# Attention scores of two heads in the two halves of the TensorE array, with one maximum over two PSUM banks

### What is the reference?

```python
xn = layernorm(x)                              # (8, 512, 256)
q = lora_linear(xn, Wq, bq, Aq, Bq); k = xn @ Wk.T + bk; v = lora_linear(xn, Wv, bv, Av, Bv)
# 16 heads of 16 channels
weights = softmax(einsum('bhqd,bhkd->bhqk', q, k) / 4)
attn = einsum('bhqk,bhkd->bhqd', weights, v).reshape(B, T, C) @ Wo.T + bo
# 8 experts, the best 2 of each token: silu(x wg) * (x wu), then wd, weighted
out = x + attn + moe(xn)
```

### What does the change do?

The four heads of a unit are now held as two pairs. The even heads lie on partitions 0 to 49, the odd heads on partitions 64 to 113; each half holds three products of the parts (48 rows) and, for the transposed score, two rows with the maximum. `score_pair` issues one matmul for each half, into two PSUM banks, with one signal; `maxima` reduces both banks in one instruction. In a step, TensorE now gets a transposed score, half a value product, a transposed score, a pair of plain scores and then the side work. The stack is half as long, so `wgu_lo` has memory of its own; the rows of ones are set once, and all stacks are loaded before the experts end.

```diff
@@ -25,8 +25,10 @@
 STEPS = 2 * TT
 EPS = 1e-5
 LORA_SCALE = 4.0
-ZROW = 96
-KROWS = 98
+HP = HG // 2
+NP = HP * TT
+SROWS = 48
+TROWS = 50
 REG_TILES = NTOK // P + 1
 REG = REG_TILES * P
 SLOT_TILES = 2 * NTOK // P + E
@@ -178,17 +180,17 @@
         pad_i = sb("pad_i", [P, E], I32)
         zero_rows = sb("zero_rows", [P, C])
-        stack = sb("stack", [P, G, 2, HG * T], F32R)
+        stack = sb("stack", [P, G, 2, HP * T], F32R)
+        wgu_lo = sb("wgu_lo", [P, E, CC, 2 * C], F32R)
         v_st = sb("v_st", [P, TT, C])
         v_aug = sb("v_aug", [P, G, TT, HG, 32])
         with nc.sbuf_tensor("wd_lo", [P, E, CC, C], F32R) as wd_lo:
             pass
         probs = sb("probs", [P, 2, HG * T])
-        wgu_lo = stack[:, 2:4, :, :].rearrange("p g a n -> p (g a n)").rearrange("p (e k n) -> p e k n", e=E, k=CC)
         staged = v_aug[:, :, :, :, :].rearrange("p g t h d -> p (g t h d)")
         staged_gu = staged[:, 0:CC * 2 * C].rearrange("p (k n) -> p k n", k=CC)
         staged_d = staged[:, CC * 2 * C:CC * 3 * C].rearrange("p (k n) -> p k n", k=CC)
-        nmax = sb("nmax", [P, 2, NS])
+        nmax = sb("nmax", [P, 2, 2, NP])
         nmax_hi = sb("nmax_hi", [NS, P], F32R)
         nmax_lo = sb("nmax_lo", [NS, P], F32R)
@@ -322,13 +323,12 @@
             for s in range(8 * turns + 2, SLOT_TILES + 1):
                 step(s, s // 2, s)
-        def tiles_ahead(kind, g, i, q):
-            n = 2 * i + q
+        def pairs_ahead(kind, g, i):
             if kind != "first" or g > 0:
-                return [(2, n)]
-            return [(1 + m // NS, m % NS) for m in (2 * n, 2 * n + 1)]
+                return [(2, i)]
+            return [(1 + m // NP, m % NP) for m in (2 * i, 2 * i + 1)]
         def batches(eng, body):
             body(0, "first")
@@ -357,20 +357,24 @@
             def load_stack(a, g):
-                cols, hs = bass.ds(a * T, T), slice(HG * g, HG * g + HG)
-                q_pair = qk_scr[0, hs, :, :, cols].rearrange("h l d n -> (l d) h n")
-                k_pair = qk_scr[1, hs, :, :, cols].rearrange("h l d n -> (l d) h n")
-                k_hi, k_lo = (qk_scr[1, hs, p, :, cols].rearrange("h d n -> d h n") for p in (0, 1))
-                for row, j, src in ((0, 0, q_pair), (32, 0, q_pair), (0, 1, k_pair), (32, 1, k_lo), (48, 1, k_hi)):
-                    dst = stack[row:row + src.shape[0], g, j, :].bitcast(F32).rearrange("p (h n) -> p h n", h=HG)
-                    sp.dma_start(dst, src).then_inc(stack_in[g], 16)
+                cols = bass.ds(a * T, T)
+                for r in range(2):
+                    hs = slice(HG * g + r, HG * g + HG, 2)
+                    q_pair = qk_scr[0, hs, :, :, cols].rearrange("h l d n -> (l d) h n")
+                    k_pair = qk_scr[1, hs, :, :, cols].rearrange("h l d n -> (l d) h n")
+                    q_hi, k_hi = (qk_scr[c, hs, 0, :, cols].rearrange("h d n -> d h n") for c in (0, 1))
+                    for row, j, src in ((0, 0, q_pair), (32, 0, q_hi), (16, 1, k_pair), (0, 1, k_hi)):
+                        row += 64 * r
+                        dst = stack[row:row + src.shape[0], g, j, :].bitcast(F32).rearrange("p (h n) -> p h n", h=HP)
+                        sp.dma_start(dst, src).then_inc(stack_in[g], 16)
             def load_max(b, g, freed):
                 sp.wait_ge(misc_free, freed)
-                for row, src in ((ZROW, nmax_hi), (ZROW + 1, nmax_lo)):
-                    sp.dma_start(stack[row:row + 1, g, 0, :].bitcast(F32).rearrange("p (r q) -> p r q", r=NS),
-                                 src[:, :].bitcast(F32)).then_inc(max_in[g], 16)
+                for r in range(2):
+                    for row, src in ((64 * r + SROWS, nmax_hi), (64 * r + SROWS + 1, nmax_lo)):
+                        sp.dma_start(stack[row:row + 1, g, 0, :].bitcast(F32).rearrange("p (k q) -> p k q", k=NP),
+                                     src[NP * r:NP * r + NP, :].bitcast(F32)).then_inc(max_in[g], 16)
             load_x(0, 0)
             sp.dma_start(consts[:, :], cst).then_inc(w_in, 16)
@@ -393,11 +397,6 @@
             sp.wait_ge(zeroed, 1)
             for k in range(SPARE_TILES):
                 sp.dma_start(xg_scr[E * REG + k * P:E * REG + (k + 1) * P, :], zero_rows[:, :]).then_inc(spare_out, 16)
-            def fixed_rows(g, signal):
-                for rows, j in ((slice(64, ZROW), slice(0, 2)), (slice(ZROW, KROWS), slice(1, 2))):
-                    sp.dma_start(stack[rows, g, j, :].bitcast(F32), stack[rows, 0, j, :].bitcast(F32)).then_inc(signal, 16)
             def load_table():
@@ -458,20 +457,14 @@
                     load_xg(s + 5, c + 5)
                 if c == -2:
                     load_max(0, 0, 1)
-                if c == 1:
-                    fixed_rows(1, first_rows_in)
-                if c == SLOT_TILES - 1:
-                    sp.wait_ge(gu_full, SLOT_TILES)
-                    for g in LO_SLOTS:
-                        fixed_rows(g, rows_in)
-                        load_stack(0, g)
                 if c >= 1:
                     sp.wait_ge(y_done, s)
                     sp.dma_start(yg_scr[bass.ds(P * s - P, P), :], yt[:, (c - 1) % 2, :]).then_inc(y_out[(c - 1) % 2], 16)
                 if c == SLOT_TILES - 5:
                     for q in range(2):
                         sp.wait_ge(qk_out[q], 64 * B)
-                    load_stack(0, 1)
+                    for g in range(1, G):
+                        load_stack(0, g)
                 if c == SLOT_TILES - 3:
                     sp.wait_ge(v_out, 16 * B)
                     load_v(0)
...
@@ -627,27 +620,30 @@
                         last = pe.matmul(bank[:, 0:C], onT[:, k, P * t:P * t + P], wo_s[:, k, :], start=(k == 0), stop=(k == CC - 1))
                 last.then_inc(misc_full, 1)
-            def score(v, g, k):
+            def score_pair(v, g, k):
                 j, t = k // TT, k % TT
-                wait_if(pe, max_done, NS * v + (k - 3))
-                pe.matmul(s_ps[:, k % 4, :], stack[0:ZROW, g, 0, T * j + P * t:T * j + P * t + P],
-                          stack[0:ZROW, g, 1, T * j:T * j + T], start=True, stop=True).then_inc(s_full, 1)
+                wait_if(pe, max_done, NP * v + (k - 1))
+                for r in range(2):
+                    rows = slice(64 * r, 64 * r + SROWS)
+                    last = pe.matmul(s_ps[:, 2 * (k % 2) + r, :], stack[rows, g, 0, T * j + P * t:T * j + P * t + P],
+                                     stack[rows, g, 1, T * j:T * j + T], start=True, stop=True)
+                last.then_inc(s_full, 1)
...
@@ -715,10 +711,11 @@
             def score_t(u, g, n):
-                t, j = n // HG, n % HG
+                t, j, r = n // HG, n % HG // 2, n % 2
+                rows = slice(64 * r, 64 * r + TROWS)
                 wait_if(pe, exp_done, NS * u + (n - 1))
-                pe.matmul(st_ps[:, n % 2, :], stack[0:KROWS, g, 1, T * j + P * t:T * j + P * t + P],
-                          stack[0:KROWS, g, 0, T * j:T * j + T], start=True, stop=True).then_inc(st_full, 1)
+                pe.matmul(st_ps[:, r, :], stack[rows, g, 1, T * j + P * t:T * j + P * t + P],
+                          stack[rows, g, 0, T * j:T * j + T], start=True, stop=True).then_inc(st_full, 1)
             def attend(w, g, t, half):
@@ -745,28 +742,23 @@
                     ahead = kind != "last" or g < 2
                     for i in range(STEPS):
                         if i == 0:
-                            pe.wait_ge(max_in[g], 32 * b + 32)
+                            pe.wait_ge(max_in[g], 64 * b + 64)
                             if kind == "first" and g == 0:
                                 pe.wait_ge(stack_in[1], 16 * STACK_DMAS)
-                                pe.wait_ge(first_rows_in, 16 * 2)
-                        if i == (STEPS // 2 if kind == "first" and g == 0 else 0):
-                            if kind == "first" and g == 0:
-                                pe.wait_ge(rows_in, 16 * 2 * len(LO_SLOTS))
-                            if ahead:
-                                a = b if g < 2 else b + 1
-                                pe.wait_ge(stack_in[(g + 2) % G], 16 * STACK_DMAS * a + 16 * STACK_DMAS)
-                        for q in range(2):
-                            score_t(u, g, 2 * i + q)
-                            if ahead:
-                                for n, k in tiles_ahead(kind, g, i, q):
-                                    score(u + n, (g + n) % G, k)
-                            if q == 0:
-                                for name in uses(kind, g, i):
-                                    use(b, kind, g, name)
-                            elif i >= 2:
-                                attend(u, g, i // 2 - 1, i % 2)
-                            elif kind != "first" or g > 0:
-                                attend(u - 1, (g - 1) % G, TT - 1, i)
+                        if i == (STEPS // 2 if kind == "first" and g == 0 else 0) and ahead:
```

(53 more changed lines are left out.)

### What did one profiled run look like?

How to read it: one execution, slowest core, us unless ns; L and a number is a source line. 1 busy time by engine, 2 the same in 40 slices (tenths; PEclk the granted TensorE clock), 3 DMA queues, 4 the chain that set the end, 5 groups by cost and what they waited for, 6 DMA issues and landing times.

```text
span 930.1 us, 18896 instructions
## 1 busy us (share of the span) xinstructions
PE 841.0 (90%) x5074; PEld 523.1 (56%) x5075; DVE 627.4 (67%) x1513; ACT 432.7 (47%) x865; POOL 253.5 (27%) x311
## 2 busy tenths in 40 slices
PE   4876766765999999988999999999999999999997
PEld 2653444433888888875445545555555455555553
DVE  5555555455677777766787777787877777778741
ACT  1222222220333333333466666566665666656664
POOL 3453443441000000000343026053080350620712
PEclk9977978885999999996699999999999999999999
DMA  6376776775433333358554547364655564556410
GB/s 211 114 224 184 216 218 200 221 199 155 111 105 103 102 102 102 102 142 178 105 102 112 97 97 153 69 118 109 137 123 105 99 129 95 116 108 113 92 47 24
DMA packets 88918, 119.45 MB, mean 128 GB/s; under 512 B 10795, under 2 KB 59981, under 8 KB 88781
## 3 DMA queue, kind: packets, MB, share of 16 engines
q1 hardware_dynamic: 82162, 101.71, 44.5%
q0 software_dynamic: 6144, 16.79, 7.4%
q10 hardware_dynamic: 576, 0.52, 0.2%
HBM read 71.75 MB, written 45.09 MB: 126 GB/s over the span
## 4 chain that ended last, share of the span: by engine, by line
PE 73%; DMA 16%; SPq 3%; DVE 3%; ACT 1%; issue 1%; ACTq 1%; POOL 0%; DVEq 0%; POOLq 0%
PE st_ps L720 19%; PE o_ps L732 16%; PE s_ps L677 16%; DMA qk_scr<-qk_lo 14%; PE s_ps L634 13%; PE misc L627 3%; PE st_ps L661 2%; PE misc L619 2%; SPq L354 1%; DVE qk_lo L924 1%; ACT qk_hi L807 1%; DMA stack<-stack 1%; PE o_ps L692 1%; PE misc L692 1%; PE st_ps L583 1%
## 5 line engine op out<-in xcount | busy, mean ns | idle before, releaser
L1096 DVE TENSOR_REDUCE nmax<-s_ps 128x1 f32<-128x512 f32 x512 | 337.3, 686 | 99.7 <-PE s_ps L634 97.5
L876 ACT ACTIVATE probs<-st_ps 128x512 f32<-128x512 f32 x512 | 289.9, 597 | 182.5 <-PE st_ps L720 181.2
L720 PE MATMUL st_ps<-stack 98*128 98x512 f32 x512 | 245.6, 483 | 2.6 <-DMA stack<-stack 2.0
L634 PE MATMUL s_ps<-stack 96*128 96x512 f32 x512 | 209.9, 421 | 10.5 <-DVE qk_lo L924 10.4
L720 PEld LDWEIGHTS st_ps<-stack 98*128 98x128 f32 x512 | 98.6, 193 | 123.9 <-ACT probs L876 96.5
L732 PE MATMUL o_ps<-probs,v_aug 128*32 128x256 f32 x2048 | 166.5, 398 | 0.3 <-ACT probs L876 0.2
L634 PEld LDWEIGHTS s_ps<-stack 96*128 96x128 f32 x512 | 103.4, 202 | 25.5 <-issue 12.0
L1195 POOL COPY v_aug<-v_st 128x256 f32<-128x256 f32 x32 | 12.6, 398 | 373.5 <-DMA v_st<-v_scr 207.4
L677 PE MATMUL s_ps<-wgu_hi,qk_hi 128*128 x288 | 104.0, 402 | 0.0
L732 PEld LDWEIGHTS o_ps<-probs,v_aug 128*32 128x32 f32 x2048 | 40.8, 108 | 94.1 <-issue 61.6
L835 ACT ACTIVATE work<-s_ps 128x256 f32<-128x256 f32 x72 | 27.6, 383 | 117.6 <-PE s_ps L677 117.6
(11 more groups left out here) (151 smaller groups left out, 1030.1 us busy)
## 6 DMA issues: line engine op xcount, KB each, us to landing
stack<-qk_scr SPq DMA_DIRECT2D x96, 256.0 KB, 4.6
work<-xg_scr SPq DMA_DIRECT2D x72, 128.0 KB, 2.0
yg_scr<-work SPq DMA_DIRECT2D x72, 128.0 KB, 1.7
work<-in_x SPq DMA_DIRECT2D x16, 512.0 KB, 6.8
qk_scr<-qk_hi SPq DMA_DIRECT2D x32, 256.0 KB
qk_scr<-qk_lo SPq DMA_DIRECT2D x32, 256.0 KB
stack<-qk_scr SPq DMA_DIRECT2D x64, 128.0 KB, 6.4
v_scr<-work SPq DMA_DIRECT2D x8, 512.0 KB
```

The source lines that it names most:

```text
L634: pe.matmul(s_ps[:, k % 4, :], stack[0:ZROW, g, 0, T * j + P * t:T * j + P * t + P], stack[0:ZROW, g, 1, T * j:T * j + T], start=True, sto ...
L720: pe.matmul(st_ps[:, n % 2, :], stack[0:KROWS, g, 1, T * j + P * t:T * j + P * t + P], stack[0:KROWS, g, 0, T * j:T * j + T], start=True, ...
L876: act.activation(probs[:, t % 2, T * j:T * j + T], st_ps[:, n % 2, :], ACT.Exp, scale=float(D) ** -0.5).then_inc(exp_done, 1)
L1096: dve.tensor_reduce(nmax[:, g % 2, k:k + 1], s_ps[:, k % 4, :], X, ALU.max, negate=True).then_inc(max_done, 1)
```

### How long did it take before?

| what | value |
|---|---|
| time, median of 3 runs (lowest to highest) | 930.83 us (928.47 to 935.85) |
| span of the profiled execution | 930.1 us |
| PE busy | 841.0 us (90%) |
| DVE busy | 627.4 us (67%) |
| ACT busy | 432.7 us (47%) |
| maximum, L1096, VectorE, 512 times | 337.3 us, 686 ns each |
| exponential, L876, ScalarE, 512 times | 289.9 us, 597 ns each |
| transposed score, L720, TensorE, 512 times | 245.6 us, 483 ns each |
| plain score, L634, TensorE, 512 times | 209.9 us, 421 ns each |
| value product, L732, TensorE, 2048 times | 166.5 us, 398 ns each |

### What was predicted before the run?

TensorE was taken to set the pace in attention, VectorE and ScalarE having slack. From 930.8 us, minus 61 for overlapped scores, plus 10 for waits, minus 8 for dropped copies, gave 872 us, range 840 to 908 us.

### What happened to the run time?

The edit cost 2.9% of the run time.

The changed kernel is slower: 960.45 us as the median of four runs (955.94 to 1040.16) against 930.01 us before (from four runs), a ratio of 1.0292 with a 95% interval of 1.0221 to 1.0362. The profiled execution has a span of 953.8 us, against 930.1 us. Some executions of the changed kernel and of some experiments ran at a lower mean clock and longer (the one of 1040.16 us at 0.785 of full speed, against 0.88); ratios leave them out.

What follows compares the result with a forecast made beforehand.

Steps and rivals of the forecast that it cites:

- The step that failed: Attention loop on TensorE: one step takes 1.72 us, read from 602.00 to 603.72, and the saving was applied to 256 steps.
- One interval of 0.24 us goes from each step, 61 us: Plain scores on TensorE: the two array halves overlap, saving 0.24 us in each of 256 steps, 61 us.
- The value product waits 0.25 us in even steps; 10 us of loss remain: Value product awaiting its exponential: 0.25 us in 128 steps, 32 us at most; side matmuls cover two thirds, 10 us kept.
- The joint maximum costs no more than the two it replaces, 1.37 us: VectorE maxima: one joint maximum costs at most 1.37 us, below the new step of about 1.48 us.
- The copies of fixed rows go, 8 us less: Ahead of the first unit: copies of fixed rows go, of which 8.10 us stood alone on the chain.
- The strongest way to the other side, 955 us: TensorE halves do not overlap, the 32 us wait stays, less 8 us at the start; slower by over 1%: chance 0.09.

### Why was the prediction wrong?

I forecast 872 us (840 to 908) and the kernel takes 960.45 us, slower than the 930.01 us before. **The main cause is where the change puts half a value product: between the two transposed scores of a step.** With the product at the end of the step, as it was before, and the two halves and the joint maximum kept, the kernel takes 891.83 us, 4.5% less than before. With the order of the change alone, on scores over the full rows, it takes 956.46 us, 2.4% more. So the halves and the joint maximum do pay, and the order costs more than they bring. It costs in two ways, a low clock of TensorE and new waits. A unit below is one sequence and four heads, eight steps; the chain is the chain of work that ended last in the profile.

- *The step that failed: each step was priced at 2.4 GHz.* The forecast read a step of 1.72 us in a stretch at 2.4 GHz and took it for all 256 steps. In the changed kernel TensorE runs at 1.2 GHz from about 448 to 567 us, where it had 2.4 GHz from 459 us on before. The five units there take 113.64 us against 75.64 us, 38.0 us more, while all later units together win back 13.9 us. Five extra fp32 matmuls on constants, which took 8.8 us of the chain, made the profiled execution 22.4 us shorter (931.4 against 953.8 us), because the clock rose in them, at 464 us, and the five units took 71.3 us. Among ten executions of that kernel the time follows the mean clock, from 919.88 us at 0.942 to 1041.22 us at 0.793. That shows that the clock is a cause by itself. The clock is not the whole miss: with the five units at 71.3 us, the changed kernel's execution of 955.94 us would take about 914 us (an estimate), still above the range. The rest lies in the points that follow.
- *"One interval of 0.24 us goes from each step, 61 us": the overlap was right, and per step too small.* The pair overlaps, and the next transposed score overlaps with it, so a step that waits for nothing takes 1.22 us, 0.5 us less than 1.72. But four units at 2.4 GHz fall only from 61.14 to 58.50 us, that is 2.64 us in 32 steps, where 0.24 us in each step would give 7.7 us ahead of the waits. With the product last they fall to 55.63 us.
- *"The value product waits 0.25 us in even steps; 10 us of loss remain": seen, but too small.* Since the scores overlap, TensorE comes to the product sooner, and a step in which the product waits for the exponential takes 1.75 us against 1.22 us, 0.53 us more. Not seen at all was the product of the third step, which waits for ScalarE's copy of the last unit's output: 2.42 us against 1.22 us, once in each of 31 units. Side work after the pair also parts it from the next transposed score, which then costs 0.43 us on the chain where it cost 0.00 to 0.04 us.
- *"The joint maximum costs no more than the two it replaces, 1.37 us": held.* It takes 1225 ns.
- *"The copies of fixed rows go, 8 us less": gone, and nothing won.* The first transposed score starts 5.8 us earlier, but the first unit then waits for its maxima; its output is transposed at 459.17 us instead of 458.54 us.
- *The strongest way to the other side, 955 us, came near the time by luck: it named the wrong reason.* It had the halves not overlapping. They overlap (0.23 us on the chain for two matmuls), and the time came from the clock and from waits larger than it had.

Which property of the order keeps the clock low stays open. It is not the waits: with exponentials of half the length TensorE waited for 0.09 us in 20 and was still at 1.2 GHz, and the mean clock of even the fastest execution was 0.888, against 0.935 with the product last. It is not the halves alone, since with the product last the clock rose at 463 us, nor the order alone, since with full rows it was back at 483 us. The side work beside the product is not enough to lift the clock: moved there in the changed kernel, it did not do so between 460 and 520 us. Whether its place matters at all is open: moved away from the product that stands last, the clock rose one unit later in the profiled execution (478 us), but two of four executions had mean clocks of 0.884 and 0.886, close to the 0.88 of the changed kernel. One difference remains in the rows, which no run tested by itself: at 1.2 GHz the matmuls of one plain unit took 20.3 us in the order of the change even without the waits, and 18.9 us with the product last and the side work apart.

### What carries over to other kernels?

A price read at full clock holds only if the new order still earns that clock: look where the clock rises in the trace before, and ask what the change does to TensorE in the units just ahead of it. Change the layout and the order apart, since here the layout was worth 4.5% with the product last (891.83 us), and the order took more than that away (960.45 us). When one engine gets faster, price every wait again with its new time of arrival, above all those that come once in a unit, like the copy that frees an accumulator.

### What did the runs show of the hardware?

- TensorE can be busy all the time in the records and stay at 1.2 GHz: in the changed kernel it was busy for 10.00 of 10 us from 550 to 560 us at a granted clock of 0.50. The Trainium skill, "TensorE: Matmul & The Clock Gate", Part 1, says that "the default state is throttled, and activity releases the throttle". The fall fits it: the clock dropped in a stretch in which TensorE was busy for only 7.78 of 10 us. The late rise does not follow from the busy times of the records.
- Two matmuls of 48 rows in the two halves take 0.23 us on the chain, as long as one of 96 rows before. A transposed score in one half, behind a pair that ends in the other half, costs 0.00 to 0.04 us where it waits for nothing, and 0.43 us behind a product on all rows. The Trainium skill, "TensorE: Matmul & The Clock Gate", Part 3, "The mechanism", lists that a weight load overlaps a running matmul only if its row group differs, and names beside it loads into a background weight buffer. The halves agree with the list. The kernel before does not: its transposed and plain scores on the same 96 to 98 rows follow each other every 0.24 us, although each has a weight load of 0.19 us, and one such load (602.35 to 602.54 us) lies between the start of one score (602.34 us) and the start of the next (602.58 us).
